# Layout of the convolution weights, the rows of z, and the release of the first expert slots

### Which function is being tuned?

```python
# x: (16, 256, 512); all float32
x1 = x + ffn(adaln(x))          # bit-linear FFN, 512 -> 2 x 2048 -> 512
# depthwise causal convolution along the sequence, 16 taps per channel: w = cond (16 taps, 512 channels)
z  = conv(x1, w)
logits = z @ Wr                  # 8 experts, the best two per token, softmax over the two
out = x1
for e in range(8):
    out = out + gate[..., e:e+1] * (z @ We[e] + be[e])   # 512 -> 512
```

### Which lines change?

Staging of x1: a DMA for each half of a batch row brings x1 into a small buffer ST, and ScalarE copies it into XW, whose axes are reordered so that the 128 columns of one weight load lie side by side (they lay 64 words apart). What is late goes through two further buffers, copied by VectorE. The partitions of XW and BD, and with them the order of tokens in z, are numbered in another way. BD is zeroed and loaded in other pieces, and `conv(0)` and `conv(1)` stand later in TensorE's program. The row of z is 514 words in DRAM (520 before), written row by row out of rows of 520 words in SBUF; the second half is stored from ScalarE's queue. The gathers of the first three slots (LATE = 3) wait for a flag by slot that says whether the first half of z is enough, those from slot 3 on for both halves; before, the first gather waited for both. The four `dense` groups that stood between the convolution and the first slot are put before and behind slots 0 to 2, and the expert weights are loaded and split at other places.

```diff
-        XW = place("XW", a_x, [P, 2, CB + 1, BH, NI])
+        XW = place("XW", a_x, [P, 2, NI, CB + 1, BH])
...
-            def load_xw(b, js, first=0, end=CB):
-
-                h, bb = b // BH, b % BH
+            def stage_xw(i):
+
+                b, c = i // 2, i % 2
                 for t in range(TB):
                     sp.wait_ge(x1_out[t], 16 * b + 16)
-                for j in js:
-                    o = b * S * D + first * OB * D + j * NI
-                    sp.dma_start(XW[OB * j:OB * j + OB, h, 1 + first:1 + end, bb, :],
-                                 bass.AP(x1_d.tensor, o, [[D, OB], [OB * D, end - first], [1, NI]])).then_inc(xw_in[h], 16)
...
+                if i >= 2:
+                    sp.wait_ge(xw_copied, i - 1)
+                sp.dma_start(ST[c][:], bass.AP(x1_d.tensor, b * S * D + c * (CB // 2) * OB * D,
+                                               [[NI, P], [OB * D, CB // 2], [1, NI]])).then_inc(st_in[c], 16)
...
+            sp.wait_ge(z_done, NG)
+            sp.wait_ge(gates_in, 1)
+            sp.dma_start(z_rows(0), ZS[0][:, :, 0:ZW].bitcast(I32)).then_inc(z_out, 16)
+            sp.wait_ge(conv_done, NG + 7)
+            load_expert(0)
...
+            sp.wait_ge(slots_done, 1)
+            halves = [sp.value_load(FLAG[0:1, m:m + 1], min_val=16, max_val=32) for m in range(LATE)]
+            for half in halves:
+                sp.wait_ge(z_out, half)
+                sp.sem_inc(z_free, 1)
             sp.wait_ge(conv_done, NG + 15)
             load_expert(3)
-            store_z(1)
...
-            for h in range(2):
-                pool.wait_ge(z_out[h], 16)
...
             def gather(m):
 
                 if m >= UZ:
                     pool.wait_ge(gate_done, m - UZ + 1)
+                if m < LATE:
+                    pool.wait_ge(z_free, m + 1)
+                if m == LATE:
+                    pool.wait_ge(z_out, 32)
...
+            def copy_xw(i):
+
+                b, c = i // 2, i % 2
+                rows = NI if b < BH else IL
+                act.wait_ge(st_in[c], 16 * (i // 2 + 1))
+                nc.scalar.copy(XW[:, b // BH, 0:rows, 1 + CB // 2 * c:1 + CB // 2 * (c + 1), b % BH],
+                               ST[c][:, :, 0:rows].rearrange("p k i -> p i k")).then_inc(xw_copied, 1)
...
+            act.wait_ge(z_out, 16)
+            act.wait_ge(gates_in, 2)
+            act.wait_ge(z_done, 2 * NG)
+            nc.scalar.dma_start(z_rows(1), ZS[1][:, :, 0:ZW].bitcast(I32)).then_inc(z_out, 16)
...
-                        rows = XW[:, h, 1 - part:1 - part + CB, :, GI * g + i].rearrange("p k b -> p (k b)")
+                        rows = XW[:, h, GI * g + i, 1 - part:1 - part + CB, :].rearrange("p k b -> p (k b)")
...
-            for n in range(E // 2):
-                dense(n)
...
+                if m < E // 2 - 1:
+                    dense(m + 1)
+                if m + 1 == LATE:
+                    turn_r(m + 1, (i + 1) % UN)
```

More of the change, by code:

```diff
@@ L63, in adaln_ffn_moe @@
     UZ = 7
-    ZW = D + 8
+    ZW = D + 2
+    ZP = D + 8
+    LATE = 3
+    IL = 56
     PITCH = B * (S + OB)
@@ L110, in adaln_ffn_moe @@
         a = a_bd + NI * 2 * P
+        ST = [place(f"ST{i}", a - 4 * 2 * P + i * D, [P, CB // 2, NI]) for i in range(2)]
         GS = place("GS", a, [P, CB, BH, OB])
@@ L123, in adaln_ffn_moe @@
         GT = [place(f"GT{i}", a_h - 2 * P + P * i, [P, P]) for i in range(2)]
-        ZS = [place(f"ZS{h}", (a_h, 0)[h], [P, OB, ZW]) for h in range(2)]
-        assert OB * ZW <= (CB + 1) * BH * NI
+        ZS = [place(f"ZS{h}", (a_h, 0)[h], [P, OB, ZP]) for h in range(2)]
+        assert OB * ZP <= (CB + 1) * BH * NI
         a_s = a_h + 4 * FF
@@ L142, in adaln_ffn_moe @@
         BET = place("BET", a + D, [P, D])
+        STL = place("STL", a - 4 * (D // 2), [P, BH - 2, CB, NI - IL])
+        STB = place("STB", a_s + 5 * D, [P, CB, NI])
         TMP = place("TMP", a + 2 * D, [P, FF], I16)
@@ L197, in adaln_ffn_moe @@
         NR = NT * E
-        where = [9, 5, 6, 7, 4, 3, 2, 1]
+        where = [5, 9, 6, 7, 4, 0, 2, 1]
         W2 = place("W2", 0, [P, 11, 2, KD, D], F32R)
         WRAW = [place(f"WRAW{e}", (2 * where[e] + 1) * NEXP, [P, KD, D]) for e in range(E)]
[L201 to L205, removed]
+        assert 2 * where[1] * NEXP == a_h
+        YS = [place(f"YS{i}", 6 * NEXP + D * i, [P, D]) for i in range(UN)]
+        ZH = [place(f"ZH{i}", 6 * NEXP + D * (UN + i), [P, KD, P], F32R) for i in range(2)]
+        ZL = [place(f"ZL{i}", 6 * NEXP + D * (UN + 2 + i), [P, KD, P], F32R) for i in range(2)]
+        BEB = place("BEB", 2 * (where[1] + 1) * NEXP, [P, E, D])
         a = a_T + RING * D
         assert a == 2 * (where[3] + 1) * NEXP
-        ZR = [place(f"ZR{i}", a + ZW * i, [P, ZW]) for i in range(UZ)]
+        ZR = [place(f"ZR{i}", a + ZP * ((i + 2) % UZ), [P, ZP]) for i in range(UZ)]
         AOH = [place(f"AOH{i}", a_v - BH * S + CC * P // 2 * i, [P, P, CC], BF16) for i in range(2)]
         MW = (MT + 7) // 8 * 8
-        b = a + UZ * ZW
+        b = a + UZ * ZP
         RE, PADR = (place(n, b + MW * i, [P, MT]) for i, n in enumerate(("RE", "PADR")))
@@ L251, in adaln_ffn_moe @@
         BEFI, BEFF = place("BEFI", a + 16, [P, UN], I32), place("BEFF", a + 16 + 8, [P, UN + 1])
-        assert a + 32 <= a_s + 8 * D + 2 * NR
+        HEND, HSTEP, HTOP = (place(n, a + 32 + 8 * i, [1, E]) for i, n in enumerate(("HEND", "HSTEP", "HTOP")))
+        HSUM = place("HSUM", a + 56, [1, UN, E])
+        assert a + 56 + UN * E <= a_s + 8 * D + 2 * NR
         a = a_s + 8 * D + 6 * NR
@@ L298, in adaln_ffn_moe @@
         x1_out = [sem(f"x1_out{t}") for t in range(2)]
-        xw_in, z_out = [sem(f"xw_in{h}") for h in range(2)], [sem(f"z_out{h}") for h in range(2)]
-        ext_in, fin_zero = sem("ext_in"), sem("fin_zero")
+        st_in, xw_copied, xw_v = [sem(f"st_in{i}") for i in range(2)], sem("xw_copied"), sem("xw_v")
+        z_out, z_free = sem("z_out"), sem("z_free")
+        ext_in = sem("ext_in")
         const = sem("const")
@@ L324, in adaln_ffn_moe @@
         bd_zero, bd_zero_v = sem("bd_zero"), sem("bd_zero_v")
-        bd_in = [sem(f"bd_in{i}") for i in range(5)]
+        bd_in = [sem(f"bd_in{i}") for i in range(3)]
         conv_done, z_done = sem("conv_done"), sem("z_done")
@@ L342, in adaln_ffn_moe, with z_rows @@
         dense_done, acc_done = sem("dense_done"), sem("acc_done")
-        VM2 = 31
-        PIECES = [(IC, NI), (0, 12), (12, IA), (IA, IB), (IB, IC)]
+        VM2 = 28
+        PIECES = [(0, 4), (4, 12), (12, IA), (IA, IB), (IB, IC), (IC, NI)]
+        LATE_XW = 2 * (B - 2)
         def group(r):
-            return (r - 1) % NG if r < NG else r - NG
+            return r % NG
+        def z_rows(h):
+            return bass.AP(z_d.tensor, h * BH * S * ZW, [[OB * ZW, P], [ZW, OB], [1, ZW]])
         def piece_of(g):
@@ L473, in load_xr, with stage_late, stage_last @@
                 sp.dma_start(XR[:, n % RING, :], x.rearrange("b s d -> (b s) d")[n * P:n * P + P, :]).then_inc(x_in[n % RING], 16)
-            def load_xw(b, js, first=0, end=CB):
-                h, bb = b // BH, b % BH
+            def stage_xw(i):
+                b, c = i // 2, i % 2
                 for t in range(TB):
                     sp.wait_ge(x1_out[t], 16 * b + 16)
-                for j in js:
-                    o = b * S * D + first * OB * D + j * NI
-                    sp.dma_start(XW[OB * j:OB * j + OB, h, 1 + first:1 + end, bb, :],
-                                 bass.AP(x1_d.tensor, o, [[D, OB], [OB * D, end - first], [1, NI]])).then_inc(xw_in[h], 16)
-            def load_late(last):
-                for t in range(TB):
[L488 to L493, removed]
+                if i >= 2:
+                    sp.wait_ge(xw_copied, i - 1)
+                sp.dma_start(ST[c][:], bass.AP(x1_d.tensor, b * S * D + c * (CB // 2) * OB * D,
+                                               [[NI, P], [OB * D, CB // 2], [1, NI]])).then_inc(st_in[c], 16)
+            def stage_late():
+                for t in range(TB):
+                    sp.wait_ge(x1_out[t], 16 * (B - 2))
+                sp.dma_start(STL[:].rearrange("p b k i -> p (b k) i"),
+                             bass.AP(x1_d.tensor, BH * S * D + IL, [[NI, P], [OB * D, (BH - 2) * CB], [1, NI - IL]])).then_inc(st_in[0], 16)
+            def stage_last(b):
+                for t in range(TB):
+                    sp.wait_ge(x1_out[t], 16 * b + 16)
+                if b == B - 1:
+                    sp.wait_ge(xw_v, 2)
+                sp.dma_start(STB[:], bass.AP(x1_d.tensor, b * S * D, [[NI, P], [OB * D, CB], [1, NI]])).then_inc(st_in[1], 16)
             def load_bd(i):
@@ L498, in load_bd @@
                 for j in range(NJ):
-                    sp.dma_start(BD[OB * j:OB * j + OB, first:end, j, :, :].rearrange("p i a o -> p i (a o)"),
+                    sp.dma_start(BD[j:P:NJ, first:end, j, :, :].rearrange("p i a o -> p i (a o)"),
```

(151 more changed lines are left out.)

106 lines of the change are left out of this document (50 added, 56 removed).

### Where does the old version spend its time?

One profiled execution on the slowest core, in us unless ns is written; L12 is line 12 of the kernel. 1 busy time (PEld: TensorE's weight loads), 2 busy tenths in 40 slices (PEclk: granted clock), 3 DMA queues, 4 the chain that ended last, 5 costly groups with the idle time before them and its releaser, 6 DMA issues.

```text
span 885.7 us, 13368 instructions
## 1 busy us (share of the span) xinstructions
PE 792.5 (89%) x3874; PEld 539.6 (61%) x3874; DVE 540.1 (61%) x769; ACT 409.1 (46%) x688; POOL 493.1 (56%) x754
## 2 busy tenths in 40 slices
PE   2746599999999999999997999998299999999994
PEld 0112145555555556555554999997178888888883
DVE  2478989888888888588753231446074475444442
ACT  2056466667766665566651222342062333333331
POOL 1047788777787777477532000000367588888873
PEclk9777799999999999899998989999599999999998
DMA  9983147686788786387555503837968689999995
GB/s 358 393 315 93 30 84 120 137 163 146 144 139 153 151 136 140 87 145 123 117 112 99 98 14 73 209 150 177 300 130 148 110 160 169 167 168 167 168 157 81
DMA packets 209910, 133.48 MB, mean 151 GB/s; under 512 B 170463, under 2 KB 174559, under 8 KB 208431
## 3 DMA queue, kind: packets, MB, share of 16 engines
q1 hardware_dynamic: 194238, 96.10, 46.3%
q0 software_dynamic: 15456, 36.47, 22.9%
q10 hardware_dynamic: 144, 0.07, 0.0%
HBM read 73.99 MB, written 37.62 MB: 126 GB/s over the span
## 4 chain that ended last, share of the span: by engine, by line
PE 76%; DMA 9%; SPq 5%; DVE 4%; issue 2%; POOL 2%; ACT 1%; POOLq 0%; DVEq 0%; ACTq 0%
PE PS L1766 19%; PE PS L1648 12%; PE PS L1596 12%; PE PS L1573 11%; PE PS L1585 11%; PE PS L1617 3%; PE PS L1750 3%; DMA z_scratch<-ZS 2%; SPq L421 2%; DMA WRT<-in_Wr 2%; PE PS L1626 2%; PE PS L1608 1%; PE PS L1738 1%; DMA X<-in_x 1%; DMA out_x<-YS,IDS 1%
## 5 line engine op out<-in xcount | busy, mean ns | idle before, releaser
L1766 PE MATMUL PS<-W,ZH 128*128 x552 | 178.3, 404 | 0.8 <-DVE ZL L1476 0.4
L1573 PE MATMUL PS<-W,QyT 128*128 128x512 bf16 x512 | 126.4, 392 | 26.2 <-DMA QyT<-Qy 14.7
L864 POOL DMA_INDIRECT out_x<-YS,IDS x69 | 110.5, 1601 | 47.3 <-issue 23.5
L855 POOL DMA_INDIRECT ZR<-z_scratch,IDG x69 | 70.7, 1025 | 104.5 <-DMA z_scratch<-ZS 83.7
L1596 PE MATMUL PS<-W,QT 128*128 128x512 bf16 x512 | 117.9, 384 | 5.2 <-DMA QT<-Qh 5.2
L1585 PE MATMUL PS<-W,QyT 128*128 128x512 bf16 x512 | 122.1, 382 | 0.0
L1078 ACT ACTIVATE YS<-YS,SG 128x512 f32<-128x512 f32 x69 | 50.0, 724 | 140.3 <-DVE YS L1496 140.3
L1648 PE MATMUL PS<-BD,XW 128*128 128x128 f32 x512 | 113.8, 383 | 0.0
L1648 PEld LDWEIGHTS PS<-BD,XW 128*128 128x128 f32 x512 | 112.8, 311 | 0.2
L1766 PEld LDWEIGHTS PS<-W,ZH 128*128 128x128 f32 x552 | 99.6, 190 | 19.8 <-issue 2.3
L925 ACT ACTIVATE SG<-PS,sm 128x1024 f32<-128x1024 f32 x64 | 71.4, 1115 | 85.8 <-PE PS L1573 85.8
(11 more groups left out here) (249 smaller groups left out, 1174.0 us busy)
## 6 DMA issues: line engine op xcount, KB each, us to landing
z_scratch<-ZS SPq DMA_DIRECT2D x2, 4160.0 KB, 22.0
X<-in_x SPq DMA_DIRECT2D x32, 256.0 KB, 10.0
out_x<-X SPq DMA_DIRECT2D x32, 256.0 KB, 2.5
WRAW<-in_We SPq DMA_DIRECT2D x8, 1024.0 KB, 9.7
XW<-out_x SPq DMA_DIRECT2D x80, 64.0 KB, 3.5
XR<-in_x SPq DMA_DIRECT2D x20, 256.0 KB, 4.1
stage<-in_w1T SPq DMA_DIRECT2D x4, 1024.0 KB, 7.9
stage<-in_w2T SPq DMA_DIRECT2D x4, 1024.0 KB, 11.9
```

Of the source, the lines that this page charges most:

```text
L855: pool.indirect_dma_start(ZR[m % UZ][:], None, z_d, bass.IndirectOffsetOnAxis(IDG[:, m:m + 1].bitcast(U32), 0)) \
L864: pool.indirect_dma_start(x1_d, bass.IndirectOffsetOnAxis(IDS[:, m:m + 1].bitcast(U32), 0), YS[m % UN][:], None, compute_op=ALU.add).then_ ...
L1573: i = nc.tensor.matmul(GP[:, a, :], QyT[t][:, k, :], W12[:, k, o:o + CH], start=(k == 0), stop=(k == KD - 1))
L1766: x = nc.tensor.matmul(bank[i], zz[i % 2][:, k, :], W2[:, bass.ds(q, 1), part, k, :].rearrange("p o d -> p (o d)"), start=(k == 0 and n == ...
```

### How fast was the old version?

| what | before |
|---|---|
| median time | 887.06 us (886.94 to 889.55) |
| the profiled execution, its own time | 887.41 us |
| its span | 885.7 us |
| TensorE matmul (PE) busy | 792.5 us, 89% |
| VectorE (DVE) busy | 540.1 us, 61% |
| GpSimd (POOL) busy | 493.1 us, 56% |
| ScalarE (ACT) busy | 409.1 us, 46% |
| share of L1648 (conv) in the chain that ended last | 12% |
| DMA z_scratch<-ZS in that chain | 2% |

### What was predicted before the run?

TensorE was taken as the bound, running conv back to back from about 483 to 606 us, its pitch set by weight loads. Sum: 887 - 49 - 5 = 833, plus about 2 for late staging: 835 us, range 817 to 855.

### Faster or slower?

The edit saved 4.0% of the run time.

The changed kernel takes 852.02 us (median of 4 executions, 850.81 to 853.76) against 887.71 us of the kernel before on the same chip: ratio 0.9597, 95% interval 0.9573 to 0.962, so 35.7 us less. The profiled execution took 851.73 us with a span of 850.0 us.

A forecast was written before the change was run, and what follows sets the result against it.

The forecast's parts named there:

- what set the pace: In conv: the strided weight load sets the pitch of 222 ns a pass; contiguous columns were expected to give 115 to 135.
- Conv's saving: In conv on TensorE: with contiguous weight columns, 512 passes save 44 to 55 us, entered in the sum as 49.
- the 2 us for late staging: Cost added to the sum for staging that comes late: about 2 us.
- The early release: Behind conv: half flags let slots 0 to 2 start on the first half of z, bringing about 5 us net.
- the second store: After conv: the 22.1 us store of z's second half, claimed largely hidden since slots 0 to 2 need only the first.
- all four dense groups: Behind conv: these ran in the gap before the first expert matmul; 11 us of TensorE work returns to the path.
- new waits of routing, weight loads and slot 3: Near conv's end: VectorE routing, expert weight loads and slot 3, needing all of z, cost 10 to 15 us.
- ScalarE's copies: In the FFN, where TensorE is the bound: the copies were counted as nothing.
- The routing on VectorE: Near conv's end: no longer hidden under a slow convolution, part of the 10 to 15 us of new waits.

### Why was the prediction right in direction and 17 us off in size?

**The main cause.** The gain of 35.7 us comes from the stride of conv's weight columns. With the columns of XW put back to steps of 64, 56 and 8 words, and all else left as changed, the kernel took 902.96 us instead of 852.02, 51 us more, and was 1.7% slower than before the change. A pass of conv (a weight load of 128 columns and its matmul) takes 113 ns with contiguous columns and 219 ns with steps of 64 words. The prediction read this from two other uses of TensorE in the old trace: pick (router logits) with strided weights and only 8 moving columns at 214 ns a pass, and route with contiguous weights. That step held; the moving operand BD has the same steps in both kernels and is not what set the pace.

The Trainium skill, "TensorE: Matmul & The Clock Gate", section "LDWEIGHTS (loading the stationary operand)", gives about the number of columns over 1.2 in nanoseconds, which for 128 columns is an estimate of 107 ns. The trace with contiguous columns (113 ns a pass at the full clock) comes near it; the strided one (219 ns) is twice that. "SBUF — State Buffer" of the Trainium skill, "Specifications (TRN2)", says that every crossing into another 16-byte line costs a penalty. The run with steps of 8 words, 32 bytes, agrees, with about 239 ns a pass.

**Conv's saving was put at 49 us; its end moved by 41.7.** The passes alone save more than forecast, 512 times 106 ns, 54 us, since a pass takes 113 ns and not 115 to 135. The step that failed is the 2 us for late staging: about 13 us were given back at conv's start. Some 6 us of them appear in the run with strided columns too, and so do not come from the faster conv. The DMA transposes (QT) that the last tile's `down` needs are issued at 479.3 us instead of 474.8, behind 16 loads of BD, conv's moving operand. The first of these loads held SyncE's queue for 6.7 us, right behind the load of a late part of x1 (STL), where later ones held it for 0.6 us; no run shows why. TensorE then stood idle for 6.2 us until route's input came, since ScalarE evicts conv's first call ahead of it and that eviction waits for those transposes. The other 7 us are mostly waits that a slow conv had covered: with strided columns the chain of waits runs over TensorE from 485.3 us on, with contiguous ones it stays on SyncE's queue, VectorE and DMAs until the fourth piece of BD came at 506.15 us. About 1.3 us of them is the granted clock, which stood at 0.50 just behind pick (516.6 to 518.6 us): conv's next 96 passes took 12.15 us instead of 10.85.

Two attempts to win conv's start back gained nothing: with `down` moved forward, and then with the DMA of a late batch row of x1 (STB) moved forward as well, the kernel took 854.59 us both times. In the first, the last tile's x1 still waited for that row's DMA; in the second, SyncE waited for a store of router logits instead, and behind its wait TensorE ran 32 passes in 6.72 us instead of 3.84, at about half clock. So conv's start hangs on the order of SyncE's queue rather than on one wait, as far as the traces show; no run took all the waits away.

**The early release was put at a gain of 5 us; the part behind conv grew by 6.1.** The prediction took the second store as largely hidden, because slots 0 to 2 would need only the first half of z. (Its 5 us come out only if the gather of 6.5 us counts as hidden too: 28.6 less 11 less 10 to 15; with the store's 22.1 us alone next to nothing would be left.) That step failed: in this data slot 2 needs the second half. Its gather waited for the store and was issued at 582.05 us; in TensorE's program slot 2's turn stands ahead of slot 1's matmuls, so TensorE did one slot and two dense groups and then stood idle for 13 us, until 589.57. The flags still brought something: with all of them set to wait for both halves, this part took 9.7 us more. The prediction put all four dense groups back onto the path, 11 us; two of them ran in that gap, and two stand on the path, 5.6 us.

**Not foreseen: the ring between ScalarE and VectorE.** In slots 3 to 6 the changed kernel puts VectorE's low part of an expert's weights ahead of the bias add; ScalarE's next high part waits behind the scaling that follows that add, and the next low part waits for the high part. This makes 6.0 us a slot where TensorE needs 3.2. With the split put back to the old slots and behind the add, the kernel took 843.37 us instead of 852.02, and this part 275.9 us instead of 285.7. The prediction had 10 to 15 us for new waits of routing, weight loads and slot 3, but named none in this place.

The part behind conv adds up, worked out from the runs and traces. Without the flags four dense groups come onto the path, +11.2; the ring is +9.8 and z's store, 22.1 to 16.7 us, -5.4. The flags take away 9.7, slot 0 and two of those dense groups in the gap. Together that is +5.9 against the +6.1 measured. The terms are not quite independent.

**What held besides.** ScalarE's copies cost nothing in the FFN: ScalarE is busy for 435.3 us instead of 409.1, and the last route of the FFN starts at 458.50 instead of 458.65 us. The routing on VectorE stayed all but hidden, although it was expected to come out: the slot list was ready at 560.3 us, conv ended at 564.3, and TensorE then waited 0.7 us for the first gather.

### What carries over to other kernels?

Where weights are loaded for every matmul, look for an instruction with few moving columns in the same trace: if it takes as long as the full one, the weight load sets the pace, and the steps of its columns are the first thing to change. When a long stage is halved, add up what it covered, above all in-order queues such as the one that issues the DMAs, and the next stage's order. An early release helps only as far as the in-order programs behind it let work through: look for the first instruction in them that still needs the late data.

### What did the runs show of the hardware that was not expected?

A step of 8 words between weight columns costs as much as one of 56 (about 239 and 235 ns a pass) and a little more than 64 (219 ns): of the steps measured, only contiguous columns (113 ns) gain. Steps of 2 to 7 words were not measured.

The store of a half of z in rows of 2,056 bytes took 16.7 us for 4112 KB (252 GB/s; 15.4 to 20.3 us in the other runs), where one run of 33,280 bytes a partition took 21.9 to 22.1 us for 4160 KB (194 GB/s). Both first halves were stored while the program issued few other transfers, so the rows look like the cause; no run changed the form of the store alone.

In the idle stretch before slot 1 the granted clock stood at half. Busy time of each engine, granted clock and DMA share of the changed kernel in two stretches, the gap before slot 1 and slots 3 to 6:

```profile
581.80:590.00 8.20, 0.43 (x2) 0.43 (x3) 0.00 (x0) 2.16 (x2) 4.73 (x5) 0.50 0.84 288
...
608.50:628.30 19.80, 13.46 (x54) 10.29 (x52) 13.18 (x15) 9.00 (x9) 7.71 (x6) 0.83 0.44 72
```

At 0.50 TensorE was granted 1.2 of its 2.4 GHz; its last matmul ahead of that stretch had ended at 576.6 us. The 12 matmuls of slot 1 then took 4.62 us in the chain instead of the 2.75 us of later slots.

At a low granted clock a contiguous pass slows down and a strided one hardly does. These are conv's first 16 passes in the changed kernel, and then in the run with strided columns (the same columns as above):

```profile
475.00:478.70 3.70, 3.61 (x16) 3.48 (x16) 0.00 (x0) 0.00 (x0) 0.00 (x0) 0.54 0.28 55
```

```profile
475.40:479.10 3.70, 3.67 (x16) 3.57 (x16) 0.00 (x0) 0.00 (x0) 0.00 (x0) 0.54 0.23 50
```

At a granted clock of 1.00 the same number of passes took 1.95 us with contiguous columns (at 492.99 us) and 3.55 us with strided ones (at 494.09 us).
